# An FNO kernel: layer 0 from three coordinate channels, x with channels on partitions, pointwise products on 32x32 parts, no turn of x at the end

## The diff under test

The host's arrays stay; the constants gain two orders of the H rows (`row_order`), one for even and one for odd layers. The coordinates are loaded into `px` with channel and row on partitions; `turn_px`, `lead_w` and `lead_h` transform the three coordinate channels into `F0`, for two groups at a time, once before the loop for chunk 0 and then inside the first two groups of the last layer for the next chunk. `expand` multiplies `F0` by the projection matrix with the modes of one slot on its diagonal blocks and so makes `S` of all 32 channels; the stage "first" is gone, and layer 0 is a layer like the next two. Its pointwise product goes from the coordinates themselves through `px_w` (fc0 times cw0). In each layer a group is done in two parts (`slot`): the inverse W of the one half of the images, the pointwise products, the inverse W of the other half, in four banks of the ring `ga` at once. V is now the operand that is held and `inv_w` the one that streams, so x comes out with channels on partitions; the pointwise product holds 32x32 weights and streams 512 columns. `turn_x` makes `x_T` straight from x, the copies on GpSimd are gone, and the last layer has no `turn_x`. The clearing of `mix_w` moves from GpSimd to VectorE.

```diff
+DFT_N = 2 * KR
+C_FWD, C_FH, C_MASK = P, P + DFT_N, P + 5 * DFT_N
+N_CONSTS = C_MASK + M
+C_IH, C_IW = N_CONSTS, N_CONSTS + 2 * H
...
+def row_order(turn):
+    place = np.arange(H)
+    a, s, b = place // 16, place // 4 % 4, place % 4
+    return 16 * a + 4 * s + b if turn else 16 * b + 4 * s + a
...
+                      mix_w[:, :, :].rearrange("p a b -> p (a b)"), D[:, :, :].rearrange("p a b -> p (a b)")]
...
-                    for i in range(NB):
-                        bc, h0 = i % 2, 16 * (i // 2)
-                        pool.wait_ge(x_written, done + NB * g + i + 1)
-                        pool.nop().then_inc(pool_passed, 1)
-                        blocks = x_X[:, g, 2 * BC * (i // 2):2 * BC * (i // 2) + 2 * BC]
-                        pool.tensor_copy(x_T[:, :, H * bc + h0:H * bc + h0 + 16].rearrange("p c (s n) -> p c s n", n=2),
-                                         blocks.rearrange("p (s a n c) -> p a c s n", s=8, a=2, n=2)[:, bc])\
-                            .then_inc(xt_ready, 1)
...
+            sp.wait_ge(dve_cleared, 1)
+            load_px(0, 0)
+            load_px(0, 1)
+            sp.wait_ge(dve_cleared, len(zeroed_dve) + 1)
+            load_mix(0)
...
+            def turn_px(chunk, part):
+                pe.wait_ge(px_in[part], (chunk + 1) * (2 * J * 16))
+                passed()
+                for g in (2 * part, 2 * part + 1):
+                    ps = ev_tile()
+                    for s in range(4):
+                        last = pe.transpose(ps[:, P * s:P * s + P], px[:, g, P * s:P * s + P], ident)
+                    last.then_inc(ev_ready, 1)
+                return n["ev"]
+            def lead_w(wx_at):
+                pe.wait_ge(ev_taken, base[0] + wx_at + 1)
+                passed()
+                ps = ev_tile()
+                passed()
+                for g in range(NG // 2):
+                    for c in range(CIN):
+                        col = DFT_N * (CIN * g + c)
+                        for cl in range(2):
+                            last = pe.matmul(ps[HALF * cl:HALF * cl + HALF, col:col + DFT_N],
+                                             wx[:, g, c, HALF * cl:HALF * cl + HALF], fwd_w, start=True, stop=True)
+                last.then_inc(ev_ready, 1)
+                return n["ev"]
+            def lead_h(y_at):
+                pe.wait_ge(ev_taken, base[0] + y_at + 1)
+                ps = ev_tile()
+                passed()
+                for g in range(NG // 2):
+                    for r in range(2):
+                        for i in range(2):
+                            k0 = KR * i + M * r
+                            last = pe.matmul(ps[HALF * i:HALF * i + NLEAD, DFT_N * g:DFT_N * g + DFT_N],
+                                             Y0[:, g, k0:k0 + M, :].rearrange("p k c -> p (k c)"),
+                                             fwd_h[1][r], start=r == 0, stop=r == 1)
+                last.then_inc(ev_ready, 1)
...
+                def expand():
+                    pe.wait_ge(pool_cleared, N_POOL)
+                    ev_free(0)
                     passed()
...
+                    for kg in range(KG):
+                        for i in range(2):
+                            ps = ga_tile() if i else ev_tile()
+                            r = slice(HALF * i, HALF * i + NLEAD + 1)
+                            pe.matmul(ps[:, 0:NG * 2 * KR], fc0_m[r, kg, :],
+                                      F0[r, :, :, :].rearrange("p g l k -> p (g l k)"), start=True, stop=True)\
+                                .then_inc(ga_ready if i else ev_ready, 1)
...
+                def slot(layer, g, cl, v_at):
+                    taken(v_at)
+                    passed()
+                    ga_free(n["ga"] + J - 1)
+                    passed()
+                    banks = [ga[(n["ga"] + b) % N_GA] for b in range(J)]
+                    n["ga"] += J
+                    def image(turn):
+                        for b0 in range(0, J, 2):
+                            for s in range(4):
+                                for bb in range(2):
+                                    im = bb ^ turn
+                                    r = slice(HALF * im, HALF * im + KR)
+                                    for half in range(2):
+                                        n0 = H * cl + 16 * (b0 + bb) + 4 * s + 2 * half
+                                        col = P * s + HALF * im
+                                        last = pe.matmul(banks[b0 + bb][HALF * half:HALF * half + HALF, col:col + HALF],
+                                                         V[r, n0:n0 + 2, :].rearrange("p n c -> p (n c)"), inv_w[r, :],
+                                                         start=turn == 0 and s == 0, stop=True, skip_group_check=True)
+                                    if turn and s == 3:
+                                        last.then_inc(ga_ready, 1)
+                        return last
+                    image(0).then_inc(first_images, 1)
+                    for a in range(J):
+                        for b, ps in enumerate(banks):
+                            r = slice(CH * b, CH * b + CH)
+                            if layer == 0:
+                                pe.matmul(ps[CH * a:CH * a + CH, :], px_w[r, J * cl + a, :], px[r, g, :],
+                                          start=False, stop=True, skip_group_check=True)
+                            else:
+                                pe.matmul(ps[CH * a:CH * a + CH, :], pw_w[r, layer, :], x_X[r, g, cl, a, :],
+                                          start=False, stop=True, skip_group_check=True)
+                    done = 2 * (NG * layer + g) + cl + 1
+                    pe.wait_ge(first_images, chunk * (2 * NG * LAYERS) + done)
+                    passed()
+                    image(1)
+                    return n["ga"] - J
+                def turn_x(g, i, x_at):
+                    cl, a = i // J, i % J
+                    pe.wait_ge(ga_taken, base[1] + x_at[cl] + a + 2)
+                    passed()
+                    ps = ga_tile() if i % 2 else ev_tile()
+                    for s in range(4):
+                        last = pe.transpose(ps[:, P * s:P * s + P], x_X[:, g, cl, a, P * s:P * s + P], ident)
+                    last.then_inc(ga_ready if i % 2 else ev_ready, 1)
...
+                def middle_group(layer, g, v_at):
 
                     more = g + 1 < NG
...
+                    x_at = [slot(layer, g, 0, v_at)]
+                    d_at = turn_d(g + 1) if more else None
+                    ahead = 0 if more else TURN_X // 2
+                    for i in range(ahead):
+                        turn_x(g, i, x_at)
+                    x_at.append(slot(layer, g, 1, v_at))
+                    for i in range(ahead // 2, TURN_X // 2):
+                        turn_x(g, 2 * i, x_at)
+                        turn_x(g, 2 * i + 1, x_at)
+                        xt_at = here()
+                        if more and i < TURN_X // 2 - 1:
+                            inverse_h_pair(layer, d_at, i)
+                    y_at = forward_w(xt_at)
+                    v_at = inverse_h_pair(layer, d_at, INV_T // 2 - 1) if more else None
+                    forward_h(layer, y_at)
+                    return v_at
...
+                def last_group(layer, g, v_at, fc2_before):
+                    more = g + 1 < NG
+                    x_at = [slot(layer, g, 0, v_at)]
+                    if fc2_before is not None:
+                        fc2_before()
+                    d_at = turn_d(g + 1) if more else None
+                    x_at.append(slot(layer, g, 1, v_at))
+                    gelu_at = []
...
+                    wx_at = turn_px(chunk + 1, g) if g < 2 else None
                     if more:
...
+                        inverse_h_pair(layer, d_at, 0, shared=False)
+                    y_at = lead_w(wx_at) if g < 2 else None
                     if more:
...
+                        inverse_h_pair(layer, d_at, 1, shared=False)
                     fc1(1)
+                    if g < 2:
+                        lead_h(y_at)
                     if more:
...
+                        inverse_h_pair(layer, d_at, 2, shared=False)
...
+                def expand():
+                    for kg in range(KG):
+                        take(S[:, 0, kg, :, :].rearrange("p (g i l) k -> p i g l k", g=NG, i=2)[:, 1, :, :, 0:KR],
+                             ga_tile()[:, 0:NG * 2 * KR].rearrange("p (g l k) -> p g l k", g=NG, l=2))
...
+                def slot(g, cl):
+                    for a in range(J):
+                        take(x_X[:, g, cl, a, :], ga_tile()[:, :], ACT.Gelu)
+                def turn_x(i):
+                    take(x_T[:, :, 16 * i:16 * i + 16], ga_tile()[:, :].rearrange("p (k c) -> p c k", c=CH))
```

More of the change, by code:

```diff
@@ L51 @@
 HALF = 64
+NLEAD = CIN * M
 def mixed_modes():
@@ new lines, in dft_constants, with tile_counts @@
+        inv_w[n0:n0 + M] = (a * cos / 8).T[mixed_modes()]
```

(244 more changed lines are left out.)

576 lines of the change are left out of this document (219 added, 357 removed).

## The program it belongs to

```python
def _spectral_conv(x, w):                       # x: B, 32, 64, 64
    x_ft = jnp.fft.rfft2(x, norm='ortho')
    out = jnp.einsum('bixy,ioxy->boxy', x_ft[:, :, :20, :20], w.astype(x_ft.dtype))
    out_ft = jnp.zeros((B, w.shape[1], H, W // 2 + 1), dtype=x_ft.dtype)
    out_ft = out_ft.at[:, :, :20, :20].set(out)
    return jnp.fft.irfft2(out_ft, s=(H, W), norm='ortho')

x = coords @ fc0_w + fc0_b                      # 3 -> 32 channels
x = jnp.transpose(x, (0, 3, 1, 2))
for sw, cw, cb in ((sw0, cw0, cb0), (sw1, cw1, cb1), (sw2, cw2, cb2), (sw3, cw3, cb3)):
    x1 = _spectral_conv(x, sw)
    x2 = jnp.einsum('bchw,oc->bohw', x, cw) + cb[None, :, None, None]
    x = _gelu(x1 + x2)
x = jnp.transpose(x, (0, 2, 3, 1))
x = _gelu(x @ fc1_w + fc1_b)                    # 32 -> 64
return (x @ fc2_w + fc2_b)[..., 0]              # 64 -> 1
```

## Baseline

| | before |
|---|---|
| time, median of 3 runs | 6109.01 us (6098.14 to 6116.59) |
| span of the profiled execution | 6111.6 us |
| TensorE products busy (PE) | 5471.1 us, 90% |
| TensorE weight loads busy (PEld) | 4101.2 us, 67% |
| VectorE busy (DVE) | 2831.3 us, 46% |
| ScalarE busy (ACT) | 2626.4 us, 43% |
| GpSimd busy (POOL) | 1102.3 us, 18% |
| instructions | 273,580 |

### Its profile

How to read it: one execution, slowest core, us unless ns; L and a number is a source line. 1 busy time by engine, 2 the same in 40 slices (tenths; PEclk the granted TensorE clock), 3 DMA queues, 4 the chain that set the end, 5 groups by cost and what they waited for, 6 DMA issues and landing times. The chain is left out here.

```text
span 6111.6 us, 273580 instructions
## 1 busy us (share of the span) xinstructions
PE 5471.1 (90%) x119157; PEld 4101.2 (67%) x119157; DVE 2831.3 (46%) x4407; ACT 2626.4 (43%) x4958; POOL 1102.3 (18%) x1045
## 2 busy tenths in 40 slices
PE   8999999999899989989989998999999788888888
PEld 6876788677767776777677767876787443434343
DVE  4443444344434443444344434443444484848484
ACT  3334433533353335333533353334334464747473
POOL 4220322032202221222222122212221000000000
PEclk9999999999999999999999999999999798989898
DMA  2111111111111120111012102111110100000000
GB/s 35 15 14 15 20 15 15 16 19 15 15 17 18 15 25 9 16 23 17 10 14 25 14 10 25 15 15 15 17 16 4 23 1 8 1 8 1 4 1 4
DMA packets 442900, 85.90 MB, mean 14 GB/s; under 512 B 437336, under 2 KB 437608, under 8 KB 441544
## 3 DMA queue, kind: packets, MB, share of 16 engines
q1 hardware_dynamic: 439624, 67.23, 9.0%
q10 hardware_dynamic: 2048, 0.53, 0.0%
HBM read 63.51 MB, written 4.23 MB: 11 GB/s over the span
## 5 line engine op out<-in xcount | busy, mean ns | idle before, releaser
L218 POOL COPY x_T<-x_X 128x512 f32<-128x512 f32 x1024 | 1073.1, 1100 | 3548.3 <-ACTq L810 3371.0
L805 ACT ACTIVATE x_X<-ga 128x512 f32<-128x512 f32 x1280 | 751.2, 597 | 1117.5 <-PE ga L469 930.6
L658 DVE COPY x_X<-ev 128x512 f32<-128x512 f32 x640 | 438.1, 688 | 842.9 <-PE ev L488 793.6
L469 PEld LDWEIGHTS ga<-pw_rhs,x_X 64*64 64x64 f32 x32768 | 598.5, 135 | 283.6 <-issue 281.6
L658 DVE COPY V<-ev 104x512 f32<-104x512 f32 x608 | 411.1, 689 | 618.8 <-PE ev L435 459.6
L500 PEld LDWEIGHTS ev<-dft_consts,x_T 128*64 128x64 f32 x16384 | 579.7, 137 | 46.4 <-issue 45.6
L500 PE MATMUL ev<-dft_consts,x_T 128*64 128x80 f32 x16384 | 602.2, 234 | 7.0 <-POOL x_T L218 3.9
L469 PE MATMUL ga<-pw_rhs,x_X 64*64 64x64 f32 x32768 | 591.5, 218 | 9.5 <-issue 8.2
L461 PE MATMUL ga<-V,inv_w 40*64 40x512 f32 x4096 | 552.2, 603 | 30.1 <-ACT V L773 27.9
L658 DVE COPY Y<-ev 128x400 f32<-128x400 f32 (+1 forms) x768 | 462.8, 603 | 223.0 <-PE ev L500 180.5
L658 DVE COPY D<-ev 128x512 f32<-128x512 f32 x576 | 362.0, 683 | 311.9 <-PE ev L407 309.5
(11 more groups left out here) (209 smaller groups left out, 8111.3 us busy)
## 6 DMA issues: line engine op xcount, KB each, us to landing
mix_w<-in_sw SPq DMA_DIRECT2D x128, 400.0 KB
coords<-in_coords SPq DMA_DIRECT2D x66, 96.0 KB, 2.1
maps<-Y SPq DMA_DIRECT2D x128, 16.0 KB
raw<-maps SPq DMA_DIRECT2D x8, 256.0 KB, 3.5
out<-out_t SPq DMA_DIRECT2D x8, 256.0 KB, 3.5
w<-in_w SPq DMA_DIRECT2D x3, 512.0 KB, 6.8
dft_consts<-in_dft ACTq DMA_DIRECT2D x1, 336.0 KB
fc_rhs<-in_fc_w SPq DMA_DIRECT2D x16, 0.4 KB
```

The costliest lines, as they stand in the source:

```text
L218: pool.tensor_copy(x_T[:, :, H * bc + h0:H * bc + h0 + 16].rearrange("p c (s n) -> p c s n", n=2), blocks.rearrange("p (s a n c) -> p a c ...
L469: last = pe.matmul(ps[HALF * bp:HALF * bp + HALF, HALF * s:HALF * s + HALF], x_X[r:r + HALF, g, col:col + HALF], pw_rhs[r:r + HALF, :], st ...
L658: dve.tensor_copy(dst, src).then_inc(ev_taken, 1)
L805: x_new = act.activation(blocks.rearrange("p (s a n) -> p s a n", s=8, a=2)[:, :, bc, :], ga[n % N_GA][:, :].rearrange("p (s n) -> p s n", ...
```

## Forecast, written ahead of the run

TensorE's work and waits were taken to bound the changed part. A chunk falls from 594 to 5 + 3 x 129 + 121 = 513 us, eight by 648 us; start-up adds 34, giving 5,495 us, range 5,400 to 5,640.

## Timing with the edit

New time over old: 0.9545, so faster.

The kernel takes 5833.94 us after the change (median of 4 runs, 5824.14 to 5840.23) against 6107.96 us before: a ratio of 0.9545, 95% interval 0.9529 to 0.9562, so 274 us faster. Forecast were 5,495 us and no more than 5,640 us.

What follows compares the result with a forecast made beforehand.

Steps and rivals of the forecast that it cites:

- The first stage gives way to some 5 us: Start of each chunk: the 66 us first stage is replaced by three-channel transforms in the last layer and ten small products, 5 us allowed.
- The 32x32 products run sixteen at once, 1.9 us a group: Pointwise product of each group: 64 instructions of 512 columns take about 1.9 us if sixteen run at once.
- The rival, four at a time at 6.8 us a group: Pointwise product: 32x32 products overlap only four at a time, 6.8 instead of 1.9 us a group, 630 us; slower 0.03.
- The inverse W as short products at 3.7 us a group: Inverse W of each group: 256 short instructions in the form of the old pointwise product, 3.7 us.
- changes of form: Inverse W and pointwise product of a group: with changes of form included they take 6.3 us, 4 us less a layer.
- the slower rival: Whole kernel: 32x32 products four at a time plus four-bank waits of another 100 us give 6,220 us; slower 0.03.
- The copies on GpSimd off the path: GpSimd's copies in the layers were taken to be off the path; no time was given for their removal.
- The last layer at 121 us: Last layer: 133 us become some 121: turn of x saves 16, slots 4; lead transforms cost about 4, four-eviction waits 4.
- Start-up 34 us longer: Before the first mix: VectorE clears the mixing weights and they load with no stage above them; 34 us added.

## Afterwards

### Why it came out at 5,834 us, and where the prediction failed

The main cause of the gain of 274 us is the stage that is gone. With its turn, forward W and forward H alone put back ahead of each chunk the kernel took 6267.8 us in a single run, 434 us more than the 5833.9 us after the change.

The forecast was 5,495 us, 339 us less than measured. Per chunk 595.6 us became 560.8, 35 us less where 81 us were forecast. Of the 46 us that are missing, 30 lie in the three middle layers, which were to lose some 8 us and took 22 us more (137.5 us each in place of 130.0), and 16 in the last layer with the stage or spread behind it. Two steps fail in the middle layers. The inverse W in short products costs more than forecast: with V streamed in 512 columns again in the otherwise changed kernel, a middle layer took 129.7 us and the kernel 5701.7 us, 132 us less. And a wait that the forecast put at nothing opens ahead of the forward W: with one pair of inverse-H products moved into it the kernel took 5761.8 us, 72 us less. The two were not run together.

- **The first stage gives way to some 5 us: right in kind.** A chunk's spread over 32 channels takes 4.3 us and the idle 3.1 us ahead of it, 7.4 us; the transforms of the three channels cost 6.6 us in the last layer, where 4 were forecast.
- **The 32x32 products run sixteen at once, 1.9 us a group: the mechanism right, the size too small.** Sixteen start within 0.12 us and two passes take 1.09 us, 2.2 us a group without stalls and 2.5 us with them. The Trainium skill, page "TensorEngine Tiling (Array Packing)", section "32×32 Mode (16 tiles)", lists sixteen such parts, and the trace agrees. A group's pointwise product fell from 4.2 to 2.6 us, idle time included. The rival, four at a time at 6.8 us a group, is out.
- **The inverse W as short products at 3.7 us a group: this step failed.** It was priced by the old pointwise product, 0.93 us for a stream of 64 instructions between two sets of long streams. Now two streams of 64 short instructions a slot, two slots a group, stand around a pointwise product of only 32, and 5.6 us a middle group is what they cost. Inverse W and pointwise product together were to take 6.3 us a group and took 8.3 on the mean of all groups, where they had taken 7.9. About 6.7 us of it are the streams without a stall (medians of 1.09 and 1.17 us a stream and 1.09 for the pointwise product). That the streams take 0.16 to 0.24 us longer than 0.93 is close to the 0.7 us a group that the forecast allowed for changes of form; that the change of form is the reason is not shown. About 1.0 us are stalls, half a microsecond a slot (1.49 us on the mean for the second stream, 1.26 for the pointwise product), and 0.6 us are idle time ahead of the slots; the sum has no term for either in a middle layer (waits for four banks stand only in the slower rival, at 100 us; the idle time ahead of the slots is 82 us in all, where it was 30 ahead of the inverse W before). With each product's stream made twice as long, and nothing else changed, the second and the first stream took 1.96 and 1.91 us: the stalls went. With eight long streams in place of the 64 short products a slot fell from 3.85 to 3.17 us.
- **The copies on GpSimd off the path, so their loss brings little: half right, and a wait was missed.** They also gave the forward W its input early: it idled 0.2 us a middle layer before and 4.2 us after, because now the eviction of the last turn feeds it directly. With one inverse-H pair put between the two, 72 of the 96 waits went.
- **The last layer at 121 us: failed.** Its starting figure of 133 us was read from a stretch that begins 6.4 us into the layer; a layer by itself took about 140 us before. The turn of x is gone from it, 15 us, and the pointwise product costs 7.6 us less. Against that the inverse W costs 10.7 us more, 6.0 of them idle time ahead of its products (3.5 for the gelus of fc1), fc1 3.7 us more, the inverse H 2.2 us more, and the lead transforms 6.6 us. That leaves about 141 us by itself, and 148.3 us with the spread where it was 205.7 with the old stage. Its granted clock fell from 0.975 to 0.920 on the mean, which can cost up to 6.7 us (an estimate: 8.0% of 148.3 us less 2.5% of 205.7 us). With long streams it took 156.0 us at 0.865, so that run does not tell what the short streams cost here. What holds this layer stays open.
- **Start-up 34 us longer: overpriced.** The first mixing starts at 43.0 us in place of 88.7. Of these 45.7 us the missing first stage accounts for 66 less 7.4, so the start itself lost about 13 us.

The clock is a rival that no run settles. Between the first and the last mixing TensorE was granted 1.2 GHz for 461 us, against 215 us before the change. The 246 us more can have cost at most half of that, 123 us of the 339 (an estimate from the two levels). It does not explain what the long streams gave back in the middle layers, where the granted clock was 0.957 with them and 0.956 without.

### What to carry to other kernels

Price a short product not by its stream alone but by what runs beside it. Between the first and the last mixing the old streams of 64 short instructions, set between long streams, had 41 products that started over 120 ns after the one before, 18 us in all; the new streams of 64, as many, had 113, 83 us in all. Swapping the held and the streamed operand to get a better layout has a price: by the steps of the layers the inverse W took some 266 us more in all (24 x 7.5 and 8 x 10.7), which eats most of the 210 us that the pointwise product and the 120 us that the missing turn gave. So count the instructions on both sides. And when a helper's copy is taken out, look at what it fed: the eviction that takes its place needs other work behind it, and here one swap in the order covered three quarters of these waits.

### What the runs showed of the hardware

TensorE's instructions arrive in packets of 16 KB on the queue q8: 958 packets for 240,593 instructions of TensorE, and 734 for 183,249 with the long streams. The difference is 224 packets for 57,344 instructions, 256 each, or some 125 products with their weight loads. In the changed kernel 99 in 100 packets start at least 3.3 us after the one before; the median is 4.4 us. A short product instruction every 15.0 ns, as in the streams of the inverse W, uses up 125 in 1.9 us, one every 27.1 ns, with the doubled stream, in 3.4 us, and there the stalls in these streams end.

Take the places between the first and the last mixing where two products in a row of the same step, in 64x64 parts with at most 80 columns, start over 120 ns apart. There are 295 in the changed kernel, 217 us in all, and in 96% the late one starts 1.15 to 1.75 us after the end of such a packet, where 12% of random moments would lie. The kernel before had them too, 264 with 175 us, so the change did not bring these stalls, it added to them. That the packet is what they waited for is inferred from these times and from the run with the doubled stream; no run changed the arrival itself. The Trainium skill, page "Runtime: NRT & Kernel Launch", section "Instruction fetch mechanics", tells of refills in blocks of 16 KiB or 256 instructions, which agrees; it calls the fetch hidden behind the issue of instructions, which these runs do not bear out for runs of short products.

TensorE's granted clock spent 461 us at 1.2 GHz between the first and the last mixing, where it had spent 215 us before the change; the engine was idle for 13% of that part, against 8%. With the long streams it was idle for 12% and spent 563 us at 1.2 GHz, so the share of idle time alone does not tell it.
